# The condition of six groups: from a matmul into PSUM to a plane that VectorE adds

**Profiler page.** The page is one execution under the profiler, slowest core; times in us unless marked ns, Lnnn a source line. Parts: engine busy times, 40 slices in busy tenths (PEclk is TensorE's granted clock), DMA queues, the critical chain, the costliest instruction groups (busy, mean ns, idle before and its releaser), DMA issues.

```text
span 410.2 us, 11258 instructions
## 1 busy us (share of the span) xinstructions
PE 397.3 (97%) x4808; PEld 338.7 (83%) x4808; DVE 289.6 (71%) x402; ACT 201.3 (49%) x352; POOL 247.1 (60%) x191
## 2 busy tenths in 40 slices
PE   7999999999999999999999999999999999999974
PEld 6799998897888878877888897789878887899862
DVE  2485427317307798878986988797799779887897
ACT  5438293443455464635554555555554633544341
POOL 5452019220406685778587677767676768577995
PEclk9999999999999999999999999999999999999995
DMA  7870195552267024472465266336924550160142
GB/s 243 286 271 2 30 357 172 164 156 96 47 178 161 2 58 139 127 218 70 134 176 163 75 193 180 94 84 189 232 64 120 157 153 27 43 188 3 54 151 106
DMA packets 38704, 55.00 MB, mean 134 GB/s; under 512 B 9712, under 2 KB 23280, under 8 KB 38008
## 3 DMA queue, kind: packets, MB, share of 16 engines
q1 hardware_dynamic: 38656, 54.31, 44.5%
HBM read 41.96 MB, written 11.02 MB: 129 GB/s over the span
## 4 chain that ended last, share of the span: by engine, by line
PE 89%; POOL 5%; DVE 2%; ACT 1%; issue 1%; DMA 1%; SPq 0%; POOLq 0%
PE psum L448 26%; PE psum L450 25%; PE psum L449 25%; PE psum L579 6%; PE psum L599 4%; PE psum L548 2%; POOL kv_lo L1239 1%; DMA xk_raw<-in_xkT_dram 1%; PE psum L498 1%; POOL w L1265 1%; POOL xk_lo L1294 1%; POOL s L1256 1%; PE psum L614 1%; POOL w L1287 1%; DVE t_red L1000 0%
## 5 line engine op out<-in xcount | busy, mean ns | idle before, releaser
L448 PE MATMUL psum<-sf_hi,wq_hi 128*128 128x512 f32 (+1 forms) x288 | 108.3, 376 | 0.8 <-DVE sf_lo L978 0.8
L450 PE MATMUL psum<-sf_hi,wq_lo 128*128 128x512 f32 (+1 forms) x288 | 105.6, 367 | 0.0
L449 PE MATMUL psum<-sf_lo,wq_hi 128*128 128x512 f32 (+1 forms) x288 | 105.3, 366 | 0.0
L776 ACT ACTIVATE qT<-psum,bq_c 128x512 f32<-128x512 f32 (+1 forms) x72 | 45.7, 641 | 96.2 <-PE psum L450 96.2
L1248 POOL TENSOR_TENSOR s<-s,comb 128x640 f32<-128x640 f32 x30 | 46.7, 1557 | 35.1 <-DVE s L989 34.9
L448 PEld LDWEIGHTS psum<-sf_hi,wq_hi 128*128 128x128 f32 x288 | 54.2, 188 | 14.6 <-issue 4.3
L450 PEld LDWEIGHTS psum<-sf_hi,wq_lo 128*128 128x128 f32 x288 | 54.3, 188 | 9.2
L449 PEld LDWEIGHTS psum<-sf_lo,wq_hi 128*128 128x128 f32 x288 | 54.3, 189 | 8.3
L1204 POOL TENSOR_TENSOR x_lo<-x_raw,x_hi 128x864 fp32r<-128x864 f32 x16 | 33.1, 2069 | 46.2 <-ACT x_hi L726 46.2
L1265 POOL TENSOR_TENSOR w<-s,t_red 128x640 f32<-128x640 f32 x30 | 38.3, 1276 | 26.5 <-DVE t_red L1005 26.0
L989 DVE STREAM_TRANSPOSE s<-psum 128x1024 f32<-128x1024 f32 x30 | 36.8, 1228 | 18.3 <-PE psum L579 17.0
(11 more groups left out here) (116 smaller groups left out, 782.4 us busy)
## 6 DMA issues: line engine op xcount, KB each, us to landing
x_raw<-in_xrT_dram SPq DMA_DIRECT2D x16, 432.0 KB, 4.3
x_tok<-in_xrow_dram SPq DMA_DIRECT2D x6, 864.0 KB
x_res<-in_xT_dram SPq DMA_DIRECT2D x16, 256.0 KB, 5.4
out_dram<-x_res SPq DMA_DIRECT2D x16, 256.0 KB, 2.2
x_more<-in_xT_dram SPq DMA_DIRECT2D x14, 256.0 KB, 4.9
out_dram<-x_more SPq DMA_DIRECT2D x14, 256.0 KB, 6.8
adj_a<-in_adj_dram SPq DMA_DIRECT2D x8, 440.0 KB, 4.1
adj_b<-in_adj_dram SPq DMA_DIRECT2D x8, 440.0 KB, 4.1
```

Source lines behind the costliest of these rows:

```text
L448: nc.tensor.matmul(ps, a_hi(c), b_hi(c), start=(c == 0), stop=False)
L449: nc.tensor.matmul(ps, a_hi(c), b_lo(c), start=False, stop=False)
L450: mm = nc.tensor.matmul(ps, a_lo(c), b_hi(c), start=False, stop=(close and c == FC - 1))
L776: nc.scalar.activation(qT[:, hp, toks], main_bank(("query", g, o))[:, 0:toks.stop - toks.start], ACT.Identity, bias=bq_c[:, hp:hp + 1]).th ...
```

**Starting point.**

| | before |
|---|---|
| median time | 412.54 us |
| time of the profiled execution | 412.77 us |
| its span | 410.2 us |
| PE busy | 397.3 us (97%) |
| VectorE / GpSimd / ScalarE busy | 289.6 / 247.1 / 201.3 us |
| PE busy, 150.4 to 351 us (five steps) | 200.6 of 200.6 us |
| VectorE busy there | 33.2 to 34.0 us of each 40 |
| PE busy, 351 to 385 us | 33.5 of 34.0 us |
| PE busy, 385 us to the end | 16.3 of 25.2 us |
| a GpSimd subtraction, 128x864 (L1204) | 2069 ns |

**Computes.**

```python
def reference(v, q, adj, W_self, b_self, w_bias, b_bias, Wq, bq, Wk, bk, Wout, bout):
    row_zero = v.sum(-1) == 0
    q_exp = jnp.where(row_zero[..., None], 0.0, q[:, None, :])
    self_feat = jnp.concatenate([v, q_exp], axis=-1) @ W_self.T + b_self
    output = self_feat
    for d in range(2):
        A = adj if d == 0 else jnp.swapaxes(adj, 1, 2)
        A = A[:, :, :20, :]
        cond, vb = A.sum(-1), A @ w_bias + b_bias
        kv = self_feat[:, :20]
        qh = (self_feat @ Wq[d].T + bq[d]).reshape(B, N, 16, 32)
        kh = (kv @ Wk[d].T + bk[d]).reshape(B, 20, 16, 32)
        aff = jnp.einsum('bnhd,bmhd->bnhm', qh, kh) / np.sqrt(32)
        aff = jnp.where(cond[:, :, None, :] > 0, aff, NEG) + vb[:, :, None, :]
        w = jax.nn.softmax(aff, axis=-1)
        out_t = jnp.einsum('bnhm,bmf->bnhf', w, kv)
        output = output + (jnp.einsum('bnhf,hgf->bnhg', out_t, Wout[d]) + bout_of_head).reshape(B, N, F)
    return v + jax.nn.relu(output)
```

**Patch.** For groups 2 to 7 the 13th matmul goes. In its place VectorE turns the row sums, spread to all partitions, into a mask (`mask`), ScalarE makes of it a plane of condition plus bias with 16 small activations a group (`spread_plane`), and VectorE adds the plane to the matmul's PSUM result into `sf` (`sum_self`). ScalarE rounds `sf` to `sf_hi` over all 128 tokens (`round_kept`), and the low half is a subtraction of the two, blocks 0 and 1 on VectorE, blocks 2 and 3 on GpSimd (`low`), in place of GpSimd's subtraction for the first 20 tokens. The condition vector is turned on its side once, in the opening, by a VectorE transpose and four copies. PE waits for the low halves block by block. VectorE's edge work and ScalarE's rows stand in another order in the step. The opening has 9 warming matmuls for 12, its first block does the products with the high half of x first (`kv_first`); the last step does eight queries, not five, before the attention of batches 0 and 1, and the scores of the last group directly behind it. The host gives the condition in all four blocks of 32 rows.

```diff
@@ -50,15 +49,21 @@
         wb_r, bb_r = sb("wb_r", [P, L]), sb("bb_r", [P, 1])
         x_raw = sb("x_raw", [P, 2, FC, 2 * R])
         x_hi, x_lo = sb("x_hi", [P, FC, REST], F32R), sb("x_lo", [P, FC, REST], F32R)
-        x_pair = sb("x_pair", [P, 2 * KH])
         x_sum = sb("x_sum", [P, REST])
         row_sum = sb("row_sum", [P, GB])
         adj_a = sb("adj_a", [P, NB * M, L], I32)
         count = sb("count", [P, NB * M])
         comb_c = [sb(f"comb_c{k}", [P, NB * M]) for k in range(2)]
+        with ExitStack() as first:
+            cond_turned = sb("cond_turned", [P, FC, FC, B], F32, first)
         comb = [sb(f"comb{k}", [P, GB, NB * M]) for k in range(2)]
         t_red = [sb(f"t_red{k}", [P, HP * NB]) for k in range(3)]
 
+        with ExitStack() as first:
+            cvec = sb("cvec", [P, F], F32R, first)
+            onehot = sb("onehot", [P, KT], F32R, first)
+            x_pair = sb("x_pair", [P, 2 * KH], F32, first)
+        plane = sb("plane", [P, FC, GB, R + 4])[:, :, :, 0:R]
         with ExitStack() as first:
             xk_hi, xk_lo = sb("xk_hi", [P, FC, KT], F32R, first), sb("xk_lo", [P, FC, KT], F32R, first)
             xk_raw = sb("xk_raw", [P, FC, KT], F32, first)
...
@@ -130,7 +137,7 @@
 
         SMALLS = 4
         NKV, NKEY, NVAL = 2 * FC, 2 * HP, D * KB
-        WARM = 12
+        WARM = 9
         PARTS = G * GB - 2
         WV, WQQ, WK, WO, WQ = 0, 4, 8, 16, 24
         LOADS = 32
...
@@ -166,8 +172,8 @@
             n = g + 1
             MAIN += [("self", n, o) for o in range(FC)] + [("query", n, o) for o in range(4)] + both_heads(g, 0)
             MAIN += [("query", n, o) for o in range(4, 7)] + both_heads(g, 2) + [("query", n, 7)]
-        MAIN += [("self", G - 1, o) for o in range(FC)] + [("query", G - 1, o) for o in range(EARLY)] + both_heads(G - 2, 0)
-        MAIN += [("query", G - 1, o) for o in range(EARLY, 10)] + both_heads(G - 2, 2)
+        MAIN += [("self", G - 1, o) for o in range(FC)] + [("query", G - 1, o) for o in range(HP)] + both_heads(G - 2, 0)
+        MAIN += [("query", G - 1, o) for o in range(HP, 10)] + both_heads(G - 2, 2)
         MAIN += [("query", G - 1, o) for o in range(10, 12)] + both_heads(G - 2, 3)
         MAIN += [("query", G - 1, o) for o in range(12, 16)] + both_heads(G - 1, 0) + both_heads(G - 1, 1)
         MAIN += [("part", G - 1, k) for k in range(4)]
@@ -204,8 +210,10 @@
                 return sf_added, g * GB + o + (1 if (g, o) in ALONE else 2)
             if kind == "part":
                 return sf_added, PARTS + o + 1
+            if kind == "self" and g < 2:
+                return sf_split, g * FC + o + 1
             if kind == "self":
-                return sf_split, g * FC + o + 1
+                return sf_summed, (g - 2) * FC + o + 1
             return q_kept, g * HP + o + 1
 
         s_last = adj_b[:].bitcast(F32).rearrange("p (a m) -> p a m", m=32)
@@ -280,7 +288,7 @@
                 if g == 2:
                     sp.wait_ge(sums_done, 2)
                 else:
-                    sp.wait_ge(onehot_done, g)
+                    sp.wait_ge(planed, (g - 2) * FC * GB)
                 sp.dma_start(x_sum[:], sum_dram.rearrange("r b -> (r b)").partition_broadcast(P)
                              ).then_inc(rows_full, 16)
...
@@ -462,6 +470,19 @@
                 three_pass(early(h * FC + o)[:, 0:KH], lambda c: wv_hi[:, o, c, :], lambda c: wv_lo[:, o, c, :],
                            lambda c: xk_hi[:, c, toks], lambda c: xk_lo[:, c, toks], ready, close=False)
 
+            def kv_first(o):
+                ps = early(o)[:, 0:KH]
+                pe.wait_ge(w_rounded, split_index(WV) + o + 1)
+                for c in range(FC):
+                    pe.wait_ge(xk_rounded, c + 1)
+                    nc.tensor.matmul(ps, wv_hi[:, o, c, :], xk_hi[:, c, 0:KH], start=(c == 0), stop=False)
+                    if c == 0:
+                        pe.wait_ge(w_split, split_index(WV) + o + 1)
+                    nc.tensor.matmul(ps, wv_lo[:, o, c, :], xk_hi[:, c, 0:KH], start=False, stop=False)
+                for c in range(FC):
+                    pe.wait_ge(xk_split, c + 1)
+                    nc.tensor.matmul(ps, wv_hi[:, o, c, :], xk_lo[:, c, 0:KH], start=False, stop=False)
+
             def kv_cond(h, o):
                 if o == 0:
...
@@ -473,14 +494,12 @@
                 pe.wait_ge(xk_summed, h + 1)
                 if h == 1:
                     pe.wait_ge(cond_split, 1)
+                    pe.wait_ge(turned, 1)
                 nc.tensor.matmul(bank[6 + h][:, 0:KH], ones[:], x_pair[:, 0:KH], start=True, stop=True
                                  ).then_inc(kv_sums_done, 1)
 
             def split_of(load):
...
@@ -488,9 +507,10 @@
             pe.wait_ge(ones_ready, 1)
             for _ in range(WARM):
                 nc.tensor.matmul(bank[7][:, 0:P], ones[:], ones[:], start=True, stop=True)
-            for o in range(FC):
+            kv_first(0)
+            for o in range(1, FC):
                 pe.wait_ge(w_split, split_index(WV) + o + 1)
-                kv_main(0, o, first_half if o == 0 else None)
+                kv_main(0, o)
             kv_sums(0)
             pe.wait_ge(cond_full, 16)
             for c in range(FC):
@@ -512,17 +532,21 @@
             for i in range(NKEY):
                 hp, h = key_unit(i)
                 cols, toks = slice(hp * P, (hp + 1) * P), slice(h * KH, (h + 1) * KH)
-                if i in (0, 4):
-                    pe.wait_ge(kv_split, (h + 1) * FC)
+
+                def inputs_ready(c):
+                    if h == 0 and hp % FC == 0:
+                        pe.wait_ge(w_split, split_index(WK + hp // FC * FC) + c + 1)
+                    if i in (0, 4):
+                        pe.wait_ge(kv_split, h * FC + c + 1)
+
                 three_pass(early(NKV + i)[:, 0:KH], lambda c: wk_hi[:, c, cols], lambda c: wk_lo[:, c, cols],
-                           lambda c: kv_hi[:, c, toks], lambda c: kv_lo[:, c, toks],
-                           split_of(WK + hp // FC * FC) if h == 0 and hp % FC == 0 else None).then_inc(key_mm, 1)
+                           lambda c: kv_hi[:, c, toks], lambda c: kv_lo[:, c, toks], inputs_ready).then_inc(key_mm, 1)
             def fresh(u):
                 i = MAIN.index(u)
                 if i >= 4:
                     old = MAIN[i - 4]
                     pe.wait_ge(*main_freed(old))
-                    if old[0] == "self":
+                    if old[0] == "self" and old[1] < 2:
                         pe.wait_ge(sf_kept, old[1] * FC + old[2] + 1)
                 elif RING[i] == 7:
...
@@ -541,23 +565,35 @@
                 cols = slice(o * P, (o + 1) * P)
                 if o == 0:
                     pe.wait_ge(x_split, (g + 1) * 2)
-                three_pass(ps, lambda c: wv_hi[:, o, c, :], lambda c: wv_lo[:, o, c, :],
-                           lambda c: x_hi[:, c, :], lambda c: x_lo[:, c, :], close=False)
-                if o == 0:
-                    pe.wait_ge(onehot_done, g + 1)
-                nc.tensor.matmul(ps, cvec[:, cols], onehot[:, 0:REST], start=False, stop=True).then_inc(sf_mm, 1)
+                mm = three_pass(ps, lambda c: wv_hi[:, o, c, :], lambda c: wv_lo[:, o, c, :],
+                                lambda c: x_hi[:, c, :], lambda c: x_lo[:, c, :], close=(g >= 2))
+                if g < 2:
+                    if o == 0:
+                        pe.wait_ge(onehot_done, g + 1)
+                    mm = nc.tensor.matmul(ps, cvec[:, cols], onehot[:, 0:REST], start=False, stop=True)
+                mm.then_inc(sf_mm, 1)
 
             def queries(g, o):
                 hp, toks = query_span(g, o)
                 ps = fresh(("query", g, o))[:, 0:toks.stop - toks.start]
                 cols = slice(hp * P, (hp + 1) * P)
-                if o == 0:
-                    pe.wait_ge(sf_split, (g + 1) * FC)
+
+                def feature_ready(c):
+                    if g == 0 and o % FC == 0:
+                        pe.wait_ge(w_split, split_index(WQ + o // FC * FC) + c + 1)
+                    if o == 0 and g < 2:
+                        pe.wait_ge(sf_split, g * FC + c + 1)
+                    elif o == 0 and c < 2:
+                        pe.wait_ge(sf_split, 2 * FC + (g - 2) * 2 + c + 1)
+                    elif o == 0:
+                        pe.wait_ge(sf_lowered, (g - 2) * 2 + c - 1)
+
+                if o == 0 and g < 2:
                     pe.wait_ge(kv_lowered, g + 1)
                 three_pass(ps, lambda c: wq_hi[:, c, cols], lambda c: wq_lo[:, c, cols],
                            lambda c: sf_hi[:, c].rearrange("p b n -> p (b n)")[:, toks],
                            lambda c: sf_lo[:, c].rearrange("p b n -> p (b n)")[:, toks],
-                           split_of(WQ + o // FC * FC) if g == 0 and o % FC == 0 else None).then_inc(q_mm, 1)
+                           feature_ready).then_inc(q_mm, 1)
 
             def scores(g, b):
@@ -662,12 +698,11 @@
```

(156 more changed lines are left out.)

**Effect.** Run time went up by 1.1%.

The changed kernel takes 418.33 us (four runs, 416.69 to 418.80) against 412.79 us of the kernel before in the same runs, a ratio of 1.0111 (95% interval 1.0085 to 1.0138): 5.5 us slower. The profiled execution took 417.93 us, its span is 416.1 us against 410.2.

A forecast was written before the change was run, and what follows sets the result against it. TensorE was taken to bound the kernel where the change acts. The terms, -4.7 us for the removed matmuls and -0.3 for the opening, give or take a small stall, gave 407.5 us, range 405.3 to 410.5.

The forecast's parts named there:

- VectorE's new order: VectorE in each step: edge work moves partly into a pause, easing a first transpose 1 us late; stalls 0 to 0.3 us.
- the new chain for block 3: Each step's VectorE sum, ScalarE rounding, GpSimd low half (about 1.4 us): longer than before, expected stalls 0 to 0.3 us.
- pause of 2.81 us: A VectorE pause in the old kernel's step, claimed to take part of the edge work that delayed its first transpose.
- What leaves TensorE in the steps comes off the end: Five steps from 150.4 to 351 us: TensorE has no idle time, so work removed there shortens the kernel.
- The saving of 4.7 us: TensorE: 24 matmuls of 432 columns removed, at 0.2 us each from start to start, not the busy time's 8.5 us.
- The opening: Start of the kernel: beginning the high products earlier gives back perhaps 0.3 of TensorE's 1.0 us wait for x's low halves.
- The strongest way to a slower time: Block 3 chain 1 us late in six steps, last step's chain losing more: about 414 us; slower by over 0.3%: 0.05.
- the end, for which nothing was counted: Last step: new order spares the last group's first scores an exponent wait, but a chain over all engines remains; counted nothing.

**Why the prediction was wrong.**

The prediction said 407.5 us (405.3 to 410.5); the time was 418.33.

The main cause is the place of one VectorE operation. The mask of the next group, which waits for row sums that go through DRAM, was put ahead of the current group's sum of exponents; VectorE stood there 20.5 us in five steps, up to 4.9 us each, with the softmax behind it, and TensorE's attention then waited 6.0 us for the turned weights. With the mask moved behind the second turn of weights, and two of the four groups of ScalarE's planes that read it moved later with it, TensorE's attention waited 0.2 us and the kernel took 408.18 us. With the row sums sent earlier in the queue, and no engine's order touched, it took 411.0 us. In the kernel before, the same move of its mark (the operation that makes `onehot` from the same sums) to the early place, with no added work, brought the same wait and took 420.86 us.

**The step that failed** is the one that took VectorE's new order as good. The prediction counted stalls of 0 to 0.3 us a step, worked out from the new chain for block 3 alone (VectorE's sum, ScalarE's rounding, GpSimd's low half); of the rest of VectorE's order it said only that edge work "partly goes into its pause of 2.81 us". It did not ask what the moved operation waits for. The five steps in which the mask waits were 1.5 to 2.8 us longer than the same steps with the mask moved later. The answer stood in the trace of before. The sums' last transfer was issued at 209.18 us, such a transfer takes 5.1 us in the median, and the mark that used its data began at 227.96 (a row of SyncE's timeline and one of VectorE's):

```profile
209.18 0.32 SPq L284 DMA_DIRECT2D x_sum<-sum_dram  x1
...
227.96 0.91 DVE L967 SCALAR_TENSOR_TENSOR onehot<-x_sum,ind 128x432 fp32r<-128x432 f32 x1
```

So the data were there at about 214 us, some 14 us before they were read. The change moved the reader to 209 us, ahead of the data.

Point by point:

- "What leaves TensorE in the steps comes off the end, as long as the engines behind it keep up": the condition failed. The step was not TensorE's any more but the ring of sums, mask, softmax, edge bias and sums again, 40.85 us in the step that begins near 199 us, where the kernel before had needed 38.9.
- The saving of 4.7 us, 24 matmuls at 0.2 us from start to start: the price of one is right (four gone made a middle step 0.8 to 1.0 us shorter), the sum was too large. With these matmuls left out and nothing in their place the kernel before came to 409.83 us, 3.0 us less.
- The hand-over of block 3 from VectorE over ScalarE to GpSimd, stalls of 0 to 0.3 us a step: small, as said, but not quite that small. In the changed kernel TensorE waited 1.2 us in all for GpSimd's low half, all of it in the last step; with the row sums sent earlier, where the mask's wait no longer hides this chain, it waited 0.35 to 0.43 us in each of five steps. The two low halves of the last step took 1.57 and 1.29 us where 1.4 was estimated by columns from 2069 ns for 864. That working gives 1.23 us for 512 columns, so that 1.4 fits the rows is luck.
- The opening was to give 0.3 us; the first scores came 1.6 us earlier. Half of it is a wait of 0.85 us for the fourth low half at the first queries of group 0. It is gone where TensorE now waits block by block; this was not tested alone.
- The strongest way to a slower time was named as block 3's chain coming 1 us late in each of six steps, with a microsecond or two lost in the last step's chain, for 414 us. The first did not happen. The stretch behind the first scores of group 6 did grow by 1.3 us, but putting the last step's old order back, with the mask later, gave 408.0 us against 408.18, which is no difference; this part stays open.

Without its early mask the change comes to about what was forecast, 408.18 us against 407.5. That this is so near is partly luck, for the terms came out otherwise: the opening gave more than was counted, the matmuls left out alone gave less, and the end, for which nothing was counted, lost 1.3 us in the changed kernel.

Through the wait of 4.92 us no operation of VectorE passed the mask, although the exponents that the next one sums were done at 208.67 us (ScalarE's row at 207.95, plus 0.72). The Trainium skill, page Perfetto Trace Analysis, section Tensor Engine Instruction, says in passing that VectorE is "strict FIFO", that is, works in the order of its queue; the trace agrees.

**What to carry to other kernels.**

When an operation moves forward in an engine's order, look up what it waits for and when that arrives in the old trace; here a slack of 14 us was used up without a word in the diff. Data that return through DRAM for the next step belong where the reader has the whole step's length to wait, and their transfer should not stand in a queue behind something that the reader's own engine finishes last, or the delay feeds itself, as in the 40.85 us from one edge bias to the next. A cheap test of such a suspicion is to move only the suspect in the old kernel.

**What the runs showed of the hardware.**

A VectorE multiplication of 128x880 took 1.06 to 1.08 us in all eight groups of the kernel before for the tile `adj_a`. With the mask later it took 2.93 or 2.94 us in six steps, each time where it met a GpSimd subtraction of 2.06 us. VectorE's timeline in one of them:

```profile
220.16 2.93 DVE L1004 TENSOR_TENSOR adj_a<-adj_a,wb_r 128x880 f32<-128x880 int32 x1
```

and GpSimd's:

```profile
220.10 2.06 POOL L1303 TENSOR_TENSOR x_lo<-x_raw,x_hi 128x864 fp32r<-128x864 f32 x1
```

GpSimd began 0.06 us before it, and 2.93 is 1.07 plus 1.86: nearly the whole of GpSimd's operation was waited out. In the kernel before it is the other way round: a GpSimd addition that took 1.29 us just before took 1.96 when it began at 229.04, inside a VectorE multiplication that ran from 228.78 to 229.85. The Trainium skill, page SBUF — State Buffer, section SBUF: two separate sides, describes a port pair that the engine which starts first, VectorE with two inputs from SBUF or GpSimd, holds for the whole instruction; the rows agree.

The granted clock of TensorE, 1.00 up to 385 us in the profiles before and after, was 0.83 on average between 360 and 370 us, a mix of its two levels of 2.4 and 1.2 GHz, in the profiled execution with the mask later. TensorE had waited 0.53 and then 0.77 us for low halves just before, at 360 and 361 us. The same two waits, 0.43 and 0.77 us, left the clock at 1.00 in the profile of the changed kernel, so such waits do not always bring it down. From 362.15 to 365.34 us fifteen matmuls stood 0.21 us apart, where the next ones stand 0.12 apart: about 1.4 us, an estimate from these rows, which is most of what the stretch behind the first scores of group 6 took longer here (59.8 us for 58.1). That execution took 409.47 us, the three others of the kernel 407.8 to 408.5.

A plane of 128x108 took ScalarE 467 ns by its row, and four in a row 1.59 us, where a 128x432 activation of the kernel before took 617 ns: four small operations, which fill as many columns as a large one, took the time of two and a half. With the mask later, where all 96 planes are made, the kernel was still 4.5 us faster than before, so ScalarE had the time.
